# The aggregation stage of a two-layer graph network, rewritten as fixed periods with six groups in flight

## Chip, cores and metric

One NeuronCore of a Trainium2 chip runs the whole program. The metric is the device time of one execution in microseconds (us), where less is better. The kernel before takes 3269.19 us (median of 3 runs, 3266.0 to 3271.73).

## What is computed

Two layers of message passing over 50,000 nodes and 25,000 edges sorted by destination. The stage that the change touches is the end of the first layer: the softmax weights of the edges (`ex`) multiply the messages (`h`), rows with one destination are summed, the sum is divided by the sum of the weights, projected, added to the node's own row, and normalised.

```python
ex = jnp.exp(a - amax[dst])
den = jax.ops.segment_sum(ex, dst, num_segments=n)
alpha = ex / (den[dst] + 1e-16)
...
agg = jax.ops.segment_sum(alpha * h, dst, num_segments=n)
agg_s = agg[:, :, :AS_].reshape(n, H * AS_)
agg_v = agg[:, :, AS_:].reshape(n, H * AV, 3)
out = node + jnp.concatenate([agg_s @ Wps, jnp.einsum('ncx,cd->ndx', agg_v, Wpv).reshape(n, CV * 3)], axis=-1)
...
x = _layernorm(x + <that layer>, axis=-1)
```

## The kernel before

The program is a row of stages, each a loop of its own with a barrier between them. The first (0 to about 1650 us) computes messages and gates for the edges and all node rows without an edge. A short one computes the maxima of the softmax. The **aggregation stage** (lines 942 to 1161, from 1703 to 2395 us) is the one that changes. The last stage (2407 us to the end) is the second layer.

The aggregation stage handles 50 groups of 512 edges, each four tiles of 128 edges. A turn of its hardware loop (25 turns, index `i`) has two groups, `u` = 0 and 1, and every buffer exists twice, once for each `u`. For one group:

- SyncE's queue (SP) loads four arrays, `hh`, `dcol_i`, `dnext` and `dline` (lines 979 to 982), and later `xd` (line 986).
- VectorE (DVE) scales the messages into `e` (helper `by_head`, line 1097) and compares destinations into `sel` (line 1117).
- TensorE (PE) sums by destination. For each tile it runs a first product `sel` x `e` (line 1033) and a second product `sel` x the sums of the tile before (line 1035), which carries an open destination on. ScalarE (ACT) copies the sums out of PSUM into `agg` (line 1065). The four tiles are a serial chain: second product, copy, second product, copy.
- DVE divides: `den`, `rden`, then `nrm_s` and `nrm_v` (lines 1121 to 1097), and computes the target row `tgt` (line 1129).
- PE transposes `nrm_s` and `nrm_v` (lines 1041 and 1044), ACT copies them to `Ts` and `Tv` (lines 1069 and 1071), PE projects with 16 small products (lines 1052 and 1053).
- DVE adds the residual `uu` (line 1136), takes the statistics `st`, `mv`, `q` (lines 1142 to 1150), GpSimd (POOL) takes the root `r` (line 1001), DVE computes `shift` and `tidx` (lines 1153 and 1156).
- ACT scales `uu` into `x1d` (line 1077, four instructions) and issues the store to `x1_dst` from its own queue (line 1081). POOL scatters `x1d` with four indirect DMAs (line 1007).

The order on each engine comes from the helper `staggered` (line 62). A group has 22 numbered steps; each engine's code names the steps in which it works (`if k == 12:` and so on), a new group of one `u` starts every 11 steps, and the second `u` runs 5.5 steps behind. Each engine executes its instructions strictly in that order and waits on counting semaphores. PSUM banks are split by `u`: banks 4u and 4u+1 for the sums, 4u+2 and 4u+3 first for the transposes and then for the projection.

Of the kernel before, what the change touches and what calls it, by code (L numbers as in the profile page):

```python
# [10 lines left out]
P = 128  # L11
# [4 lines left out]
TG = 4  # L16
# [45 lines left out]
def staggered(eng, iters, period, depth, step):  # L62
# [20 lines left out]
    for i in range(iters, iters + behind):  # L83
        turn(i)

# [26 lines left out]
def new(i, u):  # L112

    return 2 * i + u + 2
# [25 lines left out]
def build(nc, x, given, records, edge_ids, dst_grid, next_grid, before_mask, weights, vectors, ident, head_mask, out):  # L140
# [14 lines left out]
    with ExitStack() as top:  # L155
# [786 lines left out]
        with ExitStack() as ctx:  # L942
            sem = sem_in(ctx)
            stages = ["e_ex", "e_sb", "sel_sb", "agg_ps", "agg_sb", "den_sb", "rden_sb", "nrm_sb", "T_s", "T_v", "Ts_sb",
                      "Tv_sb", "p_ps", "u_ready", "bn", "mv", "q", "rstd", "shift", "x1_ready", "tidx_f", "tgt", "idx_ready", "prime"]
# [3 lines left out]
            primed_3 = sem("primed_3")  # L949

            with nc.Block() as block:
# [20 lines left out]
                @block.sync  # L972
                def _(sp):
                    def step(i, u, k):
                        if k == 0:
                            g1 = bass.ds(2 * i + u, 1)
                            wait_old(sp, s3["e_sb"], i, u)
                            wait_old(sp, s3["sel_sb"], i, u)
                            sp.dma_start(hh[u][:].rearrange(flat), h_rows[g1].rearrange(group)).then_inc(ld3[u], 16)
                            sp.dma_start(dcol_i[u][:].rearrange("p s t -> p (s t)"), dst_cols[g1].rearrange(group)).then_inc(ld3[u], 16)  # L980
                            sp.dma_start(dnext[u][:], dst_next[g1].rearrange(group)).then_inc(ld3[u], 16)
                            sp.dma_start(dline[u][:], dst_line[bass.ds(i, 1), u * GROUP:(u + 1) * GROUP].broadcast_to([P, GROUP])
                                         ).then_inc(ld3[u], 16)
                        if k == 8:
                            wait_old(sp, s3["u_ready"], i, u)
                            sp.dma_start(xd[u][:].rearrange(flat), xd_rows[bass.ds(2 * i + u, 1)].rearrange(group)).then_inc(xd3[u], 16)
# [5 lines left out]
                    staggered(sp, ITERS, 11, 22, step)  # L992
                    for u in range(2):
                        sp.wait_ge(st3[u], 16 * ITERS + 16)

                @block.gpsimd
                def _(pool):
                    def step(i, u, k):
                        if k == 15:
                            pool.wait_ge(s3["q"], new(i, u))  # L1000
                            pool.tensor_tensor(r[u][:], q[u][:], half[:, 0:TG], ALU.pow).then_inc(s3["rstd"], 1)
                        if k == 20:
                            pool.wait_ge(s3["idx_ready"], new(i, u))
                            pool.wait_ge(s3["x1_ready"], new(i, u))
                            pool.sem_inc(go, 1)
                            for t in range(TG):
                                pool.indirect_dma_start(out=x1, in_=x1d[u][:, t, :], in_offset=None,  # L1007
                                                        out_offset=bass.IndirectOffsetOnAxis(ap=tidx[u][:, t:t + 1], axis=0),
                                                        bounds_check=NP - 1, oob_is_err=False).then_inc(sc3[u], 16)
# [4 lines left out]
                    staggered(pool, ITERS, 11, 22, step)  # L1014
# [3 lines left out]
                @block.tensor  # L1018
                def _(pe):
                    def step(i, u, k):  # L1020
                        if 6 <= k < 6 + TG:

                            t = k - 6
                            n = 8 * i + 4 * u + t
                            o = psum[4 * u + t % 2][:, 0:AGG]
                            prev = agg[u][:, t - 1, :] if t else agg[1 - u][:, TG - 1, :]
                            if t == 0:
                                pe.wait_ge(s3["e_sb"], new(i, u))
                                pe.wait_ge(s3["sel_sb"], new(i, u))
                                wait_old(pe, s3["nrm_sb"], i, u)  # L1030
                            if t >= 2:
                                pe.wait_ge(s3["agg_sb"], n)
                            pe.matmul(o, sel[u][:, 0, t, :], e[u][:, t, :], start=True, stop=False)  # L1033
                            pe.wait_ge(s3["agg_sb"], n + 1)
                            pe.matmul(o, sel[u][:, 1, t, :], prev, start=False, stop=True).then_inc(s3["agg_ps"], 1)  # L1035
                        if k == 12:
                            pe.wait_ge(s3["nrm_sb"], new(i, u))
                            wait_old(pe, s3["u_ready"], i, u)
                            pe.sem_inc(go, 1)
                            for m in range(2):  # L1040
                                last = pe.transpose(psum[4 * u + 2][:, m * P:(m + 1) * P], nrm_s[u][:, 2 * m * CS:(2 * m + 2) * CS], id_sb[:])
                            last.then_inc(s3["T_s"], 1)
                            for t in range(TG):
                                last = pe.transpose(psum[4 * u + 3][0:96, t * P:(t + 1) * P], nrm_v[u][:, t, :], id_sb[:])
                            last.then_inc(s3["T_v"], 1)
                        if k == 14:
                            pe.wait_ge(s3["Ts_sb"], new(i, u))
                            pe.wait_ge(s3["Tv_sb"], new(i, u))
                            for t in range(TG):
                                o = psum[4 * u + 2 + t // 2][:, (t % 2) * D:(t % 2 + 1) * D]  # L1050
                                ee = slice(t * P, (t + 1) * P)
                                pe.matmul(o[:, 0:CS], Ts[u][:, t // 2 * P:(t // 2 + 1) * P], W(f"proj_s{t % 2}"), start=True, stop=False, skip_group_check=True)
                                last = pe.matmul(o[:, CS:D], Tv[u][:, ee], W("proj_v"), start=False, stop=True, skip_group_check=True)  # L1053
                            last.then_inc(s3["p_ps"], 1)

                    pe.wait_ge(primed_3, 1)
                    staggered(pe, ITERS, 11, 22, step)

                @block.scalar
                def _(act):  # L1060
                    def step(i, u, k):
                        if 6 <= k < 6 + TG:
                            t = k - 6
                            act.wait_ge(s3["agg_ps"], 8 * i + 4 * u + t + 2)
                            nc.scalar.activation(agg[u][:, t, :], psum[4 * u + t % 2][:, 0:AGG], ACT.Copy).then_inc(s3["agg_sb"], 1)  # L1065
# [545 lines left out]
```

## Time and profile before

| | value |
|---|---|
| median of 3 runs | 3269.19 us |
| the profiled execution, its own time | 3266.72 us |
| its span on the page | 3264.9 us |
| mean granted TensorE clock of it | 0.828 of full |
| PE, DVE, ACT, POOL busy | 80%, 64%, 46%, 46% |
| aggregation stage | 1702.85 to 2395.31 us |

The page gives busy time per engine over the whole span, so it mixes the stages. The strip of 40 slices shows them apart (one slice is 81.6 us), and the clock that TensorE was granted stands in tenths of full speed. Full speed is 2.4 GHz, the lower level 1.2 GHz. The views by window and the timeline are in us from the start of the span; a timeline row with x2 or x4 stands for that many instructions in a row of one kind.

### The profile page before, as it was taken

How to read it: one execution, taken by the hardware profiler on the slowest of the kernel's cores; microseconds unless marked ns; L12 is line 12 of the kernel's file. 1: busy time of each engine (PE TensorE's matmuls, PEld its weight loads, DVE VectorE, ACT ScalarE, POOL GpSimd, SP SyncE). 2: the span in 40 equal slices, each digit the busy share in tenths (PEclk: the TensorE clock that was granted, in tenths of full speed). 3: DMA queues.
4: the chain of work that ended last, by engine and by line, in shares of the span. 5: the costliest groups of instructions: out<-in, count | busy, mean ns of one | idle time of the engine just before them, and what ended most of it. 6: DMA issues, size and time to landing. Idle time of an engine off the chain costs nothing. (4 is left out here: it accounts for less than half of the span.)

```text
span 3264.9 us, 51793 instructions
## 1 busy us (share of the span) xinstructions
PE 2622.7 (80%) x13118; PEld 1916.0 (59%) x13118; DVE 2095.3 (64%) x6509; ACT 1497.9 (46%) x3212; POOL 1488.7 (46%) x1382
## 2 busy tenths in 40 slices
PE   1878878887887888888836777777749999999996
PEld 1546545555554655555525666666637777777774
DVE  2777877777777787787745444444426666666664
ACT  1655665665665566566513222222214444444442
POOL 3544544554454454455303333333335555555554
PEclk9888998998898899899856555555569999999998
DMA  5444544444454454445513333333234444444443
GB/s 171 134 141 129 155 133 140 147 147 136 137 156 133 134 159 135 132 146 151 115 46 113 102 111 108 111 112 113 98 88 118 123 127 129 130 130 131 131 131 67
DMA packets 263809, 412.18 MB, mean 126 GB/s; under 512 B 90418, under 2 KB 106456, under 8 KB 263554
## 3 DMA queue, kind: packets, MB, share of 16 engines
q1 hardware_dynamic: 171298, 239.85, 25.2%
q0 software_dynamic: 49280, 73.66, 9.5%
q10 hardware_dynamic: 43200, 98.32, 7.7%
q8 instruction: 11, 0.18, 0.0%
q14 instruction: 20, 0.16, 0.0%
HBM read 274.14 MB, written 152.10 MB: 131 GB/s over the span
## 5 line engine op out<-in xcount | busy, mean ns | idle before, releaser
L542 PE MATMUL banks<-r,w_sb 80*96 80x512 f32 (+1 forms) x500 | 289.7, 700 | 202.2 <-DVE p_s L706 200.2
L526 POOL TENSOR_TENSOR r<-q,half 128x4 f32<-128x4 f32 x100 | 113.4, 1134 | 551.2 <-DVE q L830 550.6
L1007 POOL DMA_INDIRECT x<-x1d,tidx x200 | 197.3, 986 | 312.2 <-ACT x1d L1077 264.5
L542 PEld LDWEIGHTS banks<-r,w_sb 80*96 80x96 f32 (+1 forms) x500 | 89.1, 191 | 352.5 <-DVE p_s L706 244.7
L502 POOL DMA_INDIRECT xg<-in_x,sidx x208 | 208.5, 1002 | 152.5 <-DVE z L738 58.4
L1136 DVE SCALAR_TENSOR_TENSOR uu<-xd,banks 128x320 f32<-128x320 f32 x100 | 44.2, 484 | 318.1 <-PE banks L1053 318.1
L1244 POOL DMA_INDIRECT xg<-x,sidx x208 | 204.4, 982 | 71.6 <-issue 60.6
L502 POOL DMA_INDIRECT xg<-in_x,didx x208 | 204.6, 984 | 57.7 <-issue 57.7
L1260 POOL DMA_INDIRECT out_rows<-od,tidx x200 | 198.8, 994 | 66.1 <-issue 66.1
L1035 PE MATMUL banks<-agg,sel 128*128 128x164 f32 x400 | 162.3, 508 | 79.7 <-ACT agg L1065 79.2
L1065 ACT ACTIVATE agg<-banks 128x164 f32<-128x164 f32 x200 | 61.5, 308 | 341.0 <-PE banks L1035 311.8
L1376 ACT ACTIVATE agg<-banks 128x192 f32<-128x192 f32 x200 | 66.8, 334 | 307.8 <-PE banks L1333 307.8
L664 ACT ACTIVATE x1n<-xn,shift,r 128x160 f32<-128x160 f32 x400 | 175.1, 511 | 67.5 <-DVE shift L802 66.5
L509 POOL TENSOR_TENSOR rstd<-ssq,half 128x16 f32<-128x16 f32 x50 | 145.0, 2900 | 100.2 <-DVE ssq L730 100.1
L1278 PE MATMUL banks<-hid,w_sb 128*128 128x512 f32 (+1 forms) x400 | 187.8, 592 | 0.0
L687 ACT ACTIVATE outn<-un,shift,r 128x160 f32<-128x160 f32 x400 | 175.1, 511 | 18.9 <-DVE shift L833 18.3
L1035 PEld LDWEIGHTS banks<-agg,sel 128*128 128x128 f32 x400 | 108.0, 315 | 113.1 <-ACT agg L1065 113.1
L609 PE MATMUL banks<-w_sb,Ts 128*128 128x96 f32 x800 | 160.9, 284 | 7.1 <-ACT Tv L674 7.1
L1254 POOL TENSOR_TENSOR r<-q,half 128x4 f32<-128x4 f32 x50 | 54.9, 1098 | 244.3 <-DVE q L1462 244.3
L610 PE MATMUL banks<-w_sb,Tv 96*128 96x96 f32 x800 | 161.6, 285 | 0.0
L609 PEld LDWEIGHTS banks<-w_sb,Ts 128*128 128x128 f32 x800 | 130.8, 201 | 52.1 <-ACT Ts L672 35.4
L1033 PE MATMUL banks<-e,sel 128*128 128x164 f32 x400 | 149.8, 477 | 13.2 <-DVE sel L1117 13.2
(233 smaller groups left out, 7794.6 us busy)
## 6 DMA issues: line engine op xcount, KB each, us to landing
ybc<-edge_rows SPq DMA_DIRECT2D x250, 192.0 KB, 4.5
ybc<-edge_rows SPq DMA_DIRECT2D x150, 256.0 KB, 4.0
xn<-in_x SPq DMA_DIRECT2D x100, 320.0 KB, 3.8
x<-x1n ACTq DMA_DIRECT2D x100, 320.0 KB, 3.1
out_rows<-outn ACTq DMA_DIRECT2D x100, 320.0 KB, 2.8
dline<-dst_line SPq DMA_DIRECT2D x100, 256.0 KB, 3.6
xd_rows<-xg SPq DMA_DIRECT2D x50, 320.0 KB, 2.2
h_rows<-h_sb ACTq DMA_DIRECT2D x50, 320.0 KB, 2.3
```

The source lines that it names most:

```text
L502: pool.indirect_dma_start(out=xg[u][:, side * TG + t, :], out_offset=None, in_=x, in_offset=bass.IndirectOffsetOnAxis(ap=idx[:, t:t + 1], ...
L542: last = pe.matmul(E(u, bank)[0:w.shape[1], 0:GROUP], w, rhs, start=(n == 0), stop=(n == len(mms) - 1))
L609: pe.matmul(o[:, 0:96], Ts[u][:, e], W("self_s"), start=True, stop=False, skip_group_check=True)
L610: last = pe.matmul(o[:, 96:192], Tv[u][:, e], W("self_v"), start=False, stop=True, skip_group_check=True)
L664: last = nc.scalar.activation(x1n[u][:, t, :], xn[u][:, t, :], ACT.Identity, scale=r1[u][:, t:t + 1], bias=shift1[u][:, t:t + 1])
L687: last = nc.scalar.activation(outn[u][:, t, :], un[u][:, t, :], ACT.Identity, scale=r2_[u][:, t:t + 1], bias=shift2[u][:, t:t + 1])
L1007: pool.indirect_dma_start(out=x1, in_=x1d[u][:, t, :], in_offset=None, out_offset=bass.IndirectOffsetOnAxis(ap=tidx[u][:, t:t + 1], axis=0 ...
L1033: pe.matmul(o, sel[u][:, 0, t, :], e[u][:, t, :], start=True, stop=False)
L1035: pe.matmul(o, sel[u][:, 1, t, :], prev, start=False, stop=True).then_inc(s3["agg_ps"], 1)
L1244: pool.indirect_dma_start(out=xg[u][:, t, :], out_offset=None, in_=x1, in_offset=bass.IndirectOffsetOnAxis(ap=sidx[u][:, t:t + 1], axis=0) ...
L1260: pool.indirect_dma_start(out=out, in_=od[u][:, t, :], in_offset=None, out_offset=bass.IndirectOffsetOnAxis(ap=tidx[u][:, t:t + 1], axis=0 ...
L1278: pe.matmul(B(u, bank)[0:w.shape[1], 0:GROUP], w, rhs, start=True, stop=True).then_inc(s4[done], 1)
```

## The change

Only the aggregation stage changes. `staggered` is replaced there by a new helper `halves`, whose body is written out for two half turns ("periods") in each turn of the hardware loop. In the period of a group number g, each engine does a fixed list of parts, each for a group a fixed number of periods back: LOAD 0, SELECT 1, TILES_3 2, PROJECT 3, SUM 4, SCALE 5. So six groups are in flight, still with two buffers of everything. The lists are

- SP: load, `xd` load of the group 3 back, store of `x1d` of the group 5 back (this store moves from ACT's queue to SP's).
- PE: tile 0 of the group 2 back; transposes of the group 3 back; tiles 1 and 2; projection of the group 3 back; tile 3.
- ACT: copy of tile 0; copies of the transposes; copy of tile 1; scaling of the group 5 back; copies of tiles 2 and 3.
- DVE: division (3 back), residual and statistics (4 back), `e` and `sel` (1 back), `shift` and `tidx` (4 back), `tgt` (2 back).
- POOL: root (4 back), scatter (5 back).

PSUM is no longer split by `u`: sums in banks 0 and 1, transposes in 2 and 3, projection in 4 and 5. The waits that guard a bank then refer to the group just before (`wait_before`) instead of two groups before. ACT no longer waits for its own scaling before a store. The computation and the number of instructions per group on the engines stay as they were. The diff, cut:

```diff
+def halves(eng, iters, behind, half):
+    late = (behind + 1) // 2
+    def turn(i):
+        for u in range(2):
+            half(i, u)
+    for i in range(late + 1):
+        turn(i)
+    with eng.Fori(late + 1, iters) as i:
+        turn(i)
+    for i in range(iters, iters + late):
+        turn(i)
+
+def in_turn(i, u):
+    def at(behind, part, *more):
+        v = u - behind
+        if not isinstance(i, int) or 0 <= i + v // 2 < ITERS:
+            part(i + v // 2, v % 2, *more)
+    return at
+
+def wait_before(eng, sem, i, u):
+    eng.wait_ge(sem, 2 * i + u + 1)
...
+            LOAD, SELECT, TILES_3, PROJECT, SUM, SCALE = range(6)
...
+                    def store_x1(i, u):
+                        sp.wait_ge(s3["x1_ready"], new(i, u))
+                        sp.dma_start(x1_dst[bass.ds(2 * i + u, 1)].rearrange(group), x1d[u][:].rearrange(flat)).then_inc(st3[u], 16)
+                    def period(i, u):
+                        at = in_turn(i, u)
+                        at(LOAD, load)
+                        at(PROJECT, load_x)
+                        at(SCALE, store_x1)
...
-                            o = psum[4 * u + t % 2][:, 0:AGG]
-                                wait_old(pe, s3["nrm_sb"], i, u)
-                            wait_old(pe, s3["u_ready"], i, u)
...
+                        o = psum[t % 2][:, 0:AGG]
+                        if not isinstance(n, int) or n >= 2:
+                            pe.wait_ge(s3["agg_sb"], n)
...
+                    def turned(i, u):
+                        pe.wait_ge(s3["nrm_sb"], new(i, u))
+                        wait_before(pe, s3["Ts_sb"], i, u)
+                        wait_before(pe, s3["Tv_sb"], i, u)
...
+                    def project(i, u):
+                        wait_before(pe, s3["u_ready"], i, u)
+                        pe.wait_ge(s3["Ts_sb"], new(i, u))
+                        pe.wait_ge(s3["Tv_sb"], new(i, u))
+                        for t in range(TG):
+                            o = psum[4 + t // 2][:, (t % 2) * D:(t % 2 + 1) * D]
...
+                    def period(i, u):
+                        at = in_turn(i, u)
+                        at(TILES_3, tile, 0)
+                        at(PROJECT, turned)
+                        at(TILES_3, tile, 1)
+                        at(TILES_3, tile, 2)
+                        at(PROJECT, project)
+                        at(TILES_3, tile, 3)
...
-                            act.wait_ge(s3["x1_ready"], new(i, u))
-                            act.dma_start(x1_dst[bass.ds(2 * i + u, 1)].rearrange(group), x1d[u][:].rearrange(flat)
-                                          ).then_inc(st3[u], 16)
...
+                    def period(i, u):
+                        at = in_turn(i, u)
+                        at(TILES_3, tile, 0)
+                        at(PROJECT, turned)
+                        at(TILES_3, tile, 1)
+                        at(SCALE, scale)
+                        at(TILES_3, tile, 2)
+                        at(TILES_3, tile, 3)
...
+                    def period(i, u):
+                        at = in_turn(i, u)
+                        at(PROJECT, normalise)
+                        at(SUM, residual)
+                        at(SELECT, select)
+                        at(SUM, shifted)
+                        at(TILES_3, target)
```

## Rows read from the trace of the kernel before

**Rows 1.** The page: granted clock in 40 slices, tenths of full speed

```profile
PEclk9888998998898899899856555555569999999998
```

**Rows 2.** Busy us by window: engines in order, then granted clock, DMA share, GB/s

```profile
1800.00:1850.00 50.00, 34.84 (x133) 30.43 (x132) 25.95 (x116) 15.07 (x39) 16.03 (x18) 0.50 0.33 104
...
2450.00:2500.00 50.00, 49.16 (x297) 37.88 (x296) 32.53 (x85) 21.34 (x51) 28.96 (x27) 1.00 0.44 115
```

**Rows 3.** Who waited for whom, 1702 to 2397 us: total us, times, longest

```profile
PE banks L1041 <- DVE nrm_v L1097: 108.6, 50, 3.1
```

**Rows 4.** Timeline, two groups on the lower clock: start, us, engine, line

```profile
1998.94 0.31 ACT L1065 ACTIVATE agg<-banks 128x164 f32<-128x164 f32 x1 [0.61 <-ACT x1d L1077]
...
1999.30 0.92 PE L1035 MATMUL banks<-agg,sel 128*128 128x164 f32 x2 [1.61 <-ACT agg L1065]
...
2000.00 0.53 PE L1052 MATMUL banks<-w_sb,Ts 128*128 128x64 f32 x2
...
2003.36 0.81 PE L1033 MATMUL banks<-e,sel 128*128 128x164 f32 x2
...
2005.11 0.92 PE L1035 MATMUL banks<-agg,sel 128*128 128x164 f32 x2
...
2006.07 0.31 ACT L1065 ACTIVATE agg<-banks 128x164 f32<-128x164 f32 x1 [1.01 <-PE banks L1035]
...
2006.61 0.17 DVE L1121 TENSOR_SCALAR den<-agg 128x16 f32<-128x16 f32 x1 [0.33 <-ACT agg L1065]
...
2008.28 0.66 PE L1041 MATMUL banks<-id_sb,nrm_s 128*128 128x128 f32 x2 [2.25 <-DVE nrm_v L1097]
...
2009.58 0.76 PE L1033 MATMUL banks<-e,sel 128*128 128x164 f32 x2
2009.64 1.22 DVE L1117 TENSOR_TENSOR sel<-dline,dcol_i 128x1024 f32<-128x1024 int32 x1
...
2010.13 0.75 PE L1035 MATMUL banks<-agg,sel 128*128 128x164 f32 x2
2010.32 1.74 ACT L1077 ACTIVATE x1d<-uu,shift,r 128x160 f32<-128x160 f32 x4
...
2012.94 1.03 POOL L1007 DMA_INDIRECT x<-x1d,tidx  x1 [5.55 <-ACT x1d L1077]
2013.06 0.91 PE L1035 MATMUL banks<-agg,sel 128*128 128x164 f32 x2 [1.63 <-ACT agg L1065]
```

**Rows 5.** Timeline, residual and statistics on DVE

```profile
1990.16 0.89 DVE L1136 SCALAR_TENSOR_TENSOR uu<-xd,banks 128x320 f32<-128x320 f32 x2 [6.68 <-PE banks L1053]
...
1992.65 0.17 DVE L1150 TENSOR_SCALAR q<-mv 128x4 f32<-128x4 f32 x1
```

**Rows 6.** Timeline, a group early in the stage on the full clock

```profile
1725.66 0.55 PE L1035 MATMUL banks<-agg,sel 128*128 128x164 f32 x2
...
1726.24 0.31 ACT L1065 ACTIVATE agg<-banks 128x164 f32<-128x164 f32 x1 [0.63 <-PE banks L1035]
...
1728.94 0.41 PE L1041 MATMUL banks<-id_sb,nrm_s 128*128 128x128 f32 x2 [2.73 <-DVE nrm_v L1097]
```

**Rows 7.** Busy us by window where the clock rises and falls (columns as in rows 2)

```profile
564.00:572.00 8.00, 8.00 (x31) 6.45 (x31) 4.70 (x12) 4.51 (x12) 0.00 (x0) 0.61 0.21 82
...
1724.00:1732.00 8.00, 3.77 (x26) 3.05 (x25) 6.55 (x29) 3.18 (x8) 1.02 (x1) 1.00 0.39 117
1732.00:1740.00 8.00, 5.45 (x26) 4.78 (x26) 3.85 (x19) 1.29 (x5) 5.09 (x5) 0.64 0.39 126
```

**Rows 8.** All second products of the sums (line 1035), ns min/median/max, first and last start

```profile
L1035 PE MATMUL banks<-agg,sel x400: 302/481/642, 1714.4 to 2373.4; 128*128 128x164 f32 x134
```

**Rows 9.** Groups by line, the root on POOL: busy us, mean ns of one

```profile
L1001 POOL TENSOR_TENSOR r<-q,half 128x4 f32<-128x4 f32 x50 | 51.7, 1034 | 128.2 <-DVE q L1150 128.2
```

**Rows 10.** The scatters of line 1007 and the landing of their transfers

```profile
L1007 POOL DMA_INDIRECT x<-x1d,tidx x200: 967/972/1090, 1733.0 to 2394.3; - x100
...
DMA to landing us min/median/max: 2.1/2.3/4.1
```

More of the change, by code:

```diff
@@ L997, in _, with root, scatter @@
                 def _(pool):
[L998 to L1009, printed above, removed]
+                    def root(i, u):
+                        pool.wait_ge(s3["q"], new(i, u))
+                        pool.tensor_tensor(r[u][:], q[u][:], half[:, 0:TG], ALU.pow).then_inc(s3["rstd"], 1)
+                    def scatter(i, u):
+                        pool.wait_ge(s3["idx_ready"], new(i, u))
+                        pool.wait_ge(s3["x1_ready"], new(i, u))
+                        pool.sem_inc(go, 1)
+                        for t in range(TG):
+                            pool.indirect_dma_start(out=x1, in_=x1d[u][:, t, :], in_offset=None,
+                                                    out_offset=bass.IndirectOffsetOnAxis(ap=tidx[u][:, t:t + 1], axis=0),
+                                                    bounds_check=NP - 1, oob_is_err=False).then_inc(sc3[u], 16)
+                    def period(i, u):
+                        at = in_turn(i, u)
+                        at(SUM, root)
+                        at(SCALE, scatter)
                     pool.wait_ge(primed_3, 1)
@@ new lines, in turned @@
+                    def turned(i, u):
+                        pe.wait_ge(s3["nrm_sb"], new(i, u))
+                        wait_before(pe, s3["Ts_sb"], i, u)
+                        wait_before(pe, s3["Tv_sb"], i, u)
+                        pe.sem_inc(go, 1)
+                        for m in range(2):
+                            last = pe.transpose(psum[2][:, m * P:(m + 1) * P], nrm_s[u][:, 2 * m * CS:(2 * m + 2) * CS], id_sb[:])
+                        last.then_inc(s3["T_s"], 1)
+                        for t in range(TG):
+                            last = pe.transpose(psum[3][0:96, t * P:(t + 1) * P], nrm_v[u][:, t, :], id_sb[:])
+                        last.then_inc(s3["T_v"], 1)
@@ new lines, in scale @@
+                    def scale(i, u):
+                        act.wait_ge(s3["shift"], new(i, u))
+                        act.wait_ge(st3[u], 16 * i + 16)
+                        act.wait_ge(sc3[u], 64 * i + 16)
+                        for t in range(TG):
+                            last = nc.scalar.activation(x1d[u][:, t, :], uu[u][:, t, :], ACT.Identity,
+                                                        scale=r[u][:, t:t + 1], bias=shift[u][:, t:t + 1])
+                        last.then_inc(s3["x1_ready"], 1)
```

221 lines of the change are left out of this document (100 added, 121 removed).

## Prediction

> **What bounds the kernel now.** I read the strip of the granted clock first. It is 8 to 10 tenths nearly everywhere, except in slices 21 to 30, where it is 5 or 6 [rows 1]. Those slices are the aggregation stage and its edges. The windows say the same: here PE is busy 34.8 of 50 us (70%) on the half clock, DVE 52%, ACT 30%, POOL 32%, and the DMA share is 0.33; in the last stage PE is busy 49.2 of 50 us on the full clock [rows 2]. So nothing in this stage is saturated. It is a loop of waits, paced by TensorE at 1.2 GHz.
>
> The timeline shows the loop. The same second product starts at 1999.30 and again at 2013.06, so a group costs 13.76 us [rows 4]. In it PE stops twice. It waits 2.25 us at 2008.28 for `nrm_v`, with nothing queued that could run (108.6 us over the 50 groups, about 2.2 us each) [rows 3, 4], and 1.63 us at 2013.06, because ACT's copy of a sum stands behind the scaling [rows 4]. PE's own issue is the rest. From the first to the last second product the stage takes 2373.4 - 1714.4 = 659.0 us, or 13.25 us for each of 49.75 group steps; the first few groups were quicker because they ran on the full clock [rows 6, 8].
>
> **The sum.** The change keeps every instruction and alters order, banks and one queue. The head of the stage (first loads, first selection) and its tail (from the last sum to the last scatter, 2373.4 to 2395.3 [rows 8, 10]) are dependency chains that no order shortens; I leave them at their cost. What changes is 49.75 periods T, so the gain is 659.0 - 49.75 T.
>
> T on the half clock. Pieces [rows 4]:
> - One product of the sums occupies PE for 2010.13 - 2009.58 = 0.55 us, a tile for 1.10.
> - Second product to the start of its copy: 2006.07 - 2005.11 = 0.96. Copy to the next second product: 1999.30 - 1998.94 = 0.36. Copy to `den`: 2006.61 - 2006.07 = 0.54. `den` to the transposes: 2008.28 - 2006.61 = 1.67. The six transposes: 2009.58 - 2008.28 = 1.30.
> - Projection: 2003.36 - 2000.00 = 3.36, say 3.4.
>
> From tile 3's second product of one period to the next: copy 0.96, `den` 0.54, division 1.67 (3.17 us; tile 0 of the next group fits in it, where PE used to stand empty), transposes 1.30 (4.47), first product 0.55 (5.02), tile 1's second product to its copy 0.96 (5.98), 0.36 to tile 2's second product (6.34), which issues 0.55 (6.89), projection 3.4 (10.29), first product of tile 3 0.55. T = 10.84 us. ACT's scaling of 1.74 us [rows 4] starts at 6.3 and ends at 8.0, well before tile 3's second product needs the copy behind it: the 1.63 us wait is gone, hidden by the projection. The wait for `nrm_v` shrinks to about 1.3 us. PE is then at work 4.4 + 1.3 + 3.4 = 9.1 of 10.84 us, 84% instead of 70%.
>
> T on the full clock. PE's pieces halve, the others stay: second product to copy 1726.24 - 1725.66 = 0.58, and the transposes start 2.70 us after that copy, `q` among it [rows 6]; half of 1.30 is 0.65. So 0.58 + 0.54 + 1.67 + 0.65 + 0.28 + 0.58 + 0.36 + 0.28 + 1.75 (projection) + 0.28 = 7.0 us. Here the cover is thin. The copy of tile 2 starts after 4.6 + 1.74 = 6.4 and is usable at 6.7, against 7.0: scaling is hidden by 0.3 us, and if that goes, each us costs 50. Three other loops lie close:
> - DVE works back to back: 2006.61 to 2010.86 for division, `tgt`, `shift`, `tidx`, `e` and `sel` (4.25 us) [rows 4], and 1990.16 to 1992.82 for residual and statistics (2.66 us) [rows 5]. Together 6.9 us.
> - POOL: from the end of scaling to the first scatter 2012.94 - (2010.32 + 1.74) = 0.88 [rows 4], four scatters at 0.97 us with 0.3 us of issue between them, 4.8 us [rows 10], the root 1.03 us [rows 9]. Together 6.7 us.
> - Buffers of the scatter: `shift` also waits until the scatter two groups back has landed. `den` to the end of scaling 5.3, then 0.88 + 4.8 + 2.3 us of landing [rows 10] + 0.2 = 13.5 us over two periods, 6.75 us each.
>
> With four loops at 6.7 to 7.0, jitter of one adds to the others; I take 7.2 us.
>
> The store of `x1d` goes to SP. It waits there for the scaling, late in the period (6.6 us on the full clock), and behind it stand the four loads of the next group, which then go out about when they would have been allowed anyway, since they wait for `sel` of the period. Selection uses them only one period later, over 5 us off. I cost it at nothing; without that cover it would be a landing per group, 2.3 us if it is like the scatters' [rows 10]. ACT loses the wait for its own scaling and one DMA issue. The Trainium skill (DMA: Bandwidth & Descriptors, Issuing engines are not separate DMA queues) says that transfers from all issuing engines share the same 16 DMA engines, so that moving one only moves the issue time; by it this part brings no bandwidth and the sum is the same. The bytes per group are unchanged, so the DMA share of 0.33 at 13.8 us becomes about 0.63 at 7.2 us [rows 2], high but not full. The new guards on shared PSUM banks wait for copies that are over by 5.3 us of the period and for a residual that is over by 4.2 us, both ahead of their use: nothing, on either clock.
>
> **Which clock.** This decides more than all the waits. The rows show a rise where PE had been busy 8.00 of 8 us on the half clock, and a fall just after a window with 3.77 of 8 us busy on the full clock [rows 7]. On the half clock the new period is dense for 9 of 10.8 us with one gap of 1.3 us: I expect it to rise within the first groups. On the full clock PE does 4.6 us of work per 7.2 us, 64%, with one gap of about 1.4 us. That is between the 47% that lost the clock and the 98% of the last stage that keeps it [rows 2, 7], so I expect it to hold mostly and to fall now and then. I take 10 of 50 steps on the half clock: 10 x 10.84 + 39.75 x 7.2 = 394.6 us. Gain 659.0 - 394.6 = 264 us. The profiled execution took 3266.7 us (span 3264.9), 2.5 us under the median of 3269.2. 3266.7 - 264 + 2.5 = **3005 us**.
>
> **Rivals.**
> 1. The clock never rises in the stage. For it: in the old order it sat at 0.50 for most of the stage although PE had dense stretches of several us. Against it: 84% busy instead of 70%. 49.75 x 10.84 = 539 us, gain 120, **3149 us**.
> 2. The clock swings, half of the groups on either level: 25 x 10.84 + 24.75 x 7.2 = 449 us, gain 210, **3059 us**. For it: 64% busy on the full clock may be too little again and again; the first groups before did swing [rows 6, 7]. The Trainium skill (TensorE: Matmul & The Clock Gate, A second HAM failure mode: psum-queue depth-cycling) tells of a kernel whose clock swings because PE pauses briefly between groups of matmuls. By that rule this rival is the outcome.
> 3. Another loop becomes the bound at T = 8.5 to 10 us on the full clock, because DMA landings stretch at twice the rate, or DVE does not run back to back. With 9.5 us on all steps: 473 us, gain 186, **3083 us**; with some half-clock groups up to 3135.
> 4. Slower than before: the landing of the scatters. The loop over two periods is 11.2 us plus the landing. It passes the old pace (2 x 13.25) once landing takes over 15.3 us; at 20 us T is 15.6 and the time 3269 + 49.75 x 2.35 = **3386 us**. Against it: the longest landing seen is 4.1 us [rows 10].
>
> That the change does nothing would need the new order to be broken up by a wait I misjudged; it would show as T near 13 and I count it with rival 4.
>
> **How the numbers follow.** Forecast (clock mostly full, 2960 to 3030) 0.55; rival 2 (3030 to 3075) 0.17; rival 3 (to 3135) 0.12; rival 1 0.11; rival 4 and no effect 0.05. The lower end is every step at 7.05 us: 351 us, gain 308, 2961. The range that leaves out rivals 1 and 4 is 2960 to 3135. A measurement of this kernel tells about 0.2% (6.5 us) from no change. Faster by more than that: 0.95. Within: 0.02. Slower: 0.03.
>
> **What would show it.** The distance between the same instruction of two groups, 7.2 us where the granted clock is full and 10.8 where it is half; the wait of PE for `nrm_v` at 1.3 to 1.4 us per group and hardly any for ACT's copies before tile 3; the clock of the stage's windows at 0.8 or above with PE at 65%; the DMA share near 0.6; the other stages unchanged. It is wrong if the clock stays at 0.50, if DVE or POOL shows long idle times behind a DMA landing, or if the last stage changes.

## The result, and the profile after

The changed kernel takes 2988.52 us (median of 4 runs, 2985.91 to 2993.03) against 3269.18 us before: a ratio of 0.914, interval 0.913 to 0.916. Its profiled execution took 2985.91 us (span 2984.1), 280.8 us less than the profiled execution before. 3005 us was forecast.

The page of the changed kernel, its strip of the granted clock [rows 1 before]. A slice is now 74.6 us, and slices 24 to 28 are the inside of the aggregation stage:

```profile
PEclk9898898998899898899988599999699999999998
```

The clock in the stage reads 9 where it read 5. The 5 and the 6 that are left are its two edges, slices 23 and 29, where TensorE has little to do.

Busy us by window of the changed kernel, two in the stage and one in the last stage (columns as in [rows 2]):

```profile
1800.00:1850.00 50.00, 35.78 (x240) 31.03 (x239) 43.97 (x188) 23.50 (x63) 36.60 (x33) 0.96 0.61 190
...
2000.00:2050.00 50.00, 36.29 (x247) 31.53 (x247) 43.45 (x186) 23.21 (x62) 35.56 (x33) 0.97 0.64 198
2150.00:2200.00 50.00, 49.15 (x297) 37.89 (x296) 29.49 (x70) 18.66 (x44) 21.85 (x20) 1.00 0.40 113
```

In 50 us the stage now runs 240 matmuls rather than 133, and VectorE, 52% busy before, is 88% busy. It, and no longer TensorE, is the fullest engine. The DMA share went from 0.33 to 0.61 and 0.64. The last stage reads as before: 49.15 of 50 us on the full clock.

The line of the second products in the changed kernel (it was line 1035, now 1081; columns as in [rows 8]):

```profile
L1081 PE MATMUL banks<-agg,sel x400: 302/303/642, 1712.9 to 2091.4; 128*128 128x164 f32 x134
```

From the first to the last of them are 378.5 us against 659.0. The difference is 280.5 us, which is the whole gain. Per group step it is 378.5 / 49.75 = 7.61 us instead of 13.25.

Who waited for whom in the changed kernel, 1700 to 2130 us (total us, times, longest):

```profile
PE banks L1089 <- DVE nrm_v L1165: 69.7, 50, 2.2
...
PEld banks L1081 <- ACT agg L1125: 22.9, 66, 0.4
```

The second wait, of the second product for a copy, in the kernel before (columns as in [rows 3]):

```profile
PE banks L1035 <- ACT agg L1065: 79.2, 48, 2.4
```

TensorE's wait for `nrm_v` fell from 108.6 to 69.7 us in total [rows 3], 1.39 us per group. The wait for a copy behind the scaling, 1.63 us at 2013.06 before [rows 4] and 79.2 us in all, is gone: of it only the weight loads (PEld) ahead of the second products wait for a copy, never over 0.4 us.

VectorE's timeline over one period of the changed kernel, from `den` of one group to `den` of the next (start, us, engine, line):

```profile
1955.59 0.17 DVE L1175 TENSOR_SCALAR den<-agg 128x16 f32<-128x16 f32 x1 [0.34 <-issue]
...
1957.12 0.88 DVE L1188 SCALAR_TENSOR_TENSOR uu<-xd,banks 128x320 f32<-128x320 f32 x2
...
1959.20 0.39 DVE L1199 BATCH_NORM_AGGREGATE mv<-st 128x2 f32<-128x6 f32 x4 [0.16 <-DVE st L1194]
...
1959.94 0.19 DVE L1208 CAST dcol<-dcol_i 128x4 f32<-128x4 int32 x1
...
1961.36 1.21 DVE L1215 TENSOR_TENSOR sel<-dline,dcol_i 128x1024 f32<-128x1024 int32 x1
...
1962.49 0.15 DVE L1220 SCALAR_TENSOR_TENSOR shift<-mv,r 128x4 f32<-128x4 f32 x1
...
1962.94 0.17 DVE L1175 TENSOR_SCALAR den<-agg 128x16 f32<-128x16 f32 x1
```

It is 7.35 us long, and in it VectorE waits once, for 0.16 us. Division takes 1.53 (1955.59 to 1957.12), residual and statistics 2.82 (to 1959.94), `e` and `sel` 2.55 (to 1962.49), the rest 0.45.

GpSimd's timeline over three periods (same columns):

```profile
1929.25 1.03 POOL L1045 TENSOR_TENSOR r<-q,half 128x4 f32<-128x4 f32 x1 [0.55 <-DVE q L1202]
1931.17 1.67 POOL L1052 DMA_INDIRECT x<-x1d,tidx  x1 [0.88 <-ACT x1d L1139]
...
1936.75 1.05 POOL L1045 TENSOR_TENSOR r<-q,half 128x4 f32<-128x4 f32 x1
1939.10 1.03 POOL L1052 DMA_INDIRECT x<-x1d,tidx  x1 [1.29 <-issue]
...
1944.91 1.03 POOL L1045 TENSOR_TENSOR r<-q,half 128x4 f32<-128x4 f32 x1 [0.95 <-DVE q L1202]
...
1952.40 1.06 POOL L1045 TENSOR_TENSOR r<-q,half 128x4 f32<-128x4 f32 x1
1954.08 1.66 POOL L1052 DMA_INDIRECT x<-x1d,tidx  x1 [0.62 <-issue]
```

The root comes every 7.50, 8.16 and 7.49 us. Those of 7.5 are what a group costs on the full clock, 0.3 us over the forecast's 7.2. In the one of 8.16 TensorE lost the clock for a while. Windows of 8 us ahead of it and around it (columns as in [rows 2]), and some of TensorE's matmuls in them:

```profile
1924.00:1932.00 8.00, 5.39 (x38) 4.68 (x38) 6.80 (x30) 3.77 (x10) 5.65 (x6) 1.00 0.64 190
1932.00:1940.00 8.00, 6.69 (x38) 6.24 (x39) 7.10 (x32) 3.47 (x9) 5.71 (x6) 0.79 0.60 194
```

```profile
1926.82 0.41 PE L1089 MATMUL banks<-id_sb,nrm_s 128*128 128x128 f32 x2 [1.85 <-DVE nrm_v L1165]
...
1932.39 0.44 PE L1081 MATMUL banks<-agg,sel 128*128 128x164 f32 x2
1934.11 0.41 PE L1089 MATMUL banks<-id_sb,nrm_s 128*128 128x128 f32 x2 [1.28 <-DVE nrm_v L1165]
...
1935.43 0.75 PE L1081 MATMUL banks<-agg,sel 128*128 128x164 f32 x2
...
1936.58 0.92 PE L1081 MATMUL banks<-agg,sel 128*128 128x164 f32 x2
...
1939.74 0.44 PE L1081 MATMUL banks<-agg,sel 128*128 128x164 f32 x2
```

The same product takes 0.44 us, then 0.75 and 0.92, then 0.44 again. Here the clock fell after the 1.28 us gap at 1934.11 and was back before 1939.74, within one period, and the group paid 0.66 us for it. The gap by itself does not explain the fall: the one of 1.85 us a period earlier, at 1926.82, was longer, and the clock stayed at 1.00.

### The profile page after: what moved, and what is told of

It reads as the page before. It is cut to its first block and busy times, and to the rows that moved or that the text cites. A ratio compares the mean times of both kernels' runs of the same rounds, so it can differ in the third digit from the quotient of the medians.

```text
span 2984.1 us, 51896 instructions
## 1 busy us (share of the span) xinstructions
PE 2432.8 (82%) x13118; PEld 1744.4 (58%) x13118; DVE 2106.3 (71%) x6509; ACT 1493.6 (50%) x3212; POOL 1510.9 (51%) x1382
## 5 line engine op out<-in xcount | busy, mean ns | idle before, releaser
L1052 POOL DMA_INDIRECT x<-x1d,tidx x200 | 218.9, 1095 | 93.1 <-issue 70.2
L1523 DVE TENSOR_TENSOR gv<-gates,o_sb 128x192 f32<-128x192 f32 x100 | 33.6, 377 | 172.3 <-ACT gates L1461 172.3
L589 PE MATMUL banks<-id_sb,z 128*96 128x128 f32 (+1 forms) x600 | 76.7, 279 | 81.5 <-DVE z L771 81.5
L634 PEld LDWEIGHTS banks<-id_sb,x1n 128*128 128x128 f32 (+1 forms) x800 | 109.6, 156 | 50.6 <-issue 48.4
L808 DVE TENSOR_TENSOR uy<-banks,y_all 128x384 f32<-128x384 f32 x50 | 27.9, 557 | 149.8 <-ACT h_sb L684 149.8
L634 PE MATMUL banks<-id_sb,x1n 128*128 128x128 f32 (+1 forms) x800 | 125.5, 309 | 3.8 <-ACT x1n L697 3.8
```

The lines of the kernel that those rows point to most:

```text
L634: last = pe.transpose(psum[bank][0:width, t * P:(t + 1) * P], x1n[u][:, t, c:c + width], id_sb[:])
```

## The experiments

All are changes of a few lines. "Stage" is the time from the first to the last second product in the profiled execution, and "step" is that divided by 49.75. The ratio is that of the mean times. The runs on one chip shared their runs of the kernel before.

| run | chip | us, median (range) | ratio, interval | stage | step |
|---|---|---|---|---|---|
| after | first | 2988.52 (2985.91 to 2993.03) | 0.9143 (0.9128 to 0.9159) | 378.5 | 7.61 |
| b_fill | A | 3164.80 (3158.61 to 3168.06) | 0.9680 (0.9664 to 0.9697) | 558.3 | 11.22 |
| a_fill | A | 2979.67 (2974.94 to 2988.50) | 0.9124 (0.9103 to 0.9145) | 371.6 | 7.47 |
| a_bn2 | A | 2981.05 (2977.09 to 2991.02) | 0.9134 (0.9114 to 0.9153) | 372.8 | 7.49 |
| a_scat3 | A | 2978.70 (2978.14 to 2979.89) | 0.9116 (0.9100 to 0.9131) | 376.2 | 7.56 |
| a_actstore | B | 2998.53 (2990.18 to 2999.46) | 0.9169 (0.9154 to 0.9185) | 386.5 | 7.77 |
| a_cont | B | 2989.93 (2986.77 to 2992.82) | 0.9151 (0.9138 to 0.9163) | 376.6 | 7.57 |
| a_bn2_scat3 | B | 2967.96 (2962.20 to 2970.50) | 0.9077 (0.9063 to 0.9090) | 367.5 | 7.39 |
| a_cont_light | B | 2958.46 (2955.20 to 2966.49) | 0.9056 (0.9039 to 0.9073) | 357.3 | 7.18 |
| a_again | C | 2989.56 (2987.07 to 2992.42) | 0.9155 (0.9142 to 0.9167) | 378.2 | 7.60 |
| a_fill_again | C | 2983.63 (2978.92 to 2984.31) | 0.9128 (0.9116 to 0.9141) | 373.2 | 7.50 |
| a_selfirst | C | 2995.99 (2987.83 to 2996.91) | 0.9166 (0.9152 to 0.9179) | 386.7 | 7.77 |
| a_fill_sel | C | 2986.15 (2984.89 to 2992.01) | 0.9148 (0.9135 to 0.9161) | 377.4 | 7.59 |

### b_fill: the old order with the clock held up

How much of the gain is only the clock? This is the kernel before, with extra matmuls in TensorE's two idle places. They write a free part of a bank that is in use, three of them between the two products of a running sum, and the kernel then no longer computes the reference's output.

```diff
+                    def filler(bank, n):
+                        for _ in range(n):
+                            pe.matmul(psum[bank][:, 256:384], id_sb[:], id_sb[:], start=True, stop=True, skip_group_check=True)
...
+                            if t == 1:
+                                filler(4 * u + 1, 3)
...
+                            filler(4 * u, 5)
```

> The kernel before, in its old order, with eight extra matmuls per group (128 columns, into unused PSUM columns, never read) placed where TensorE stood idle: five ahead of the wait for nrm_v, three ahead of the wait for ACT's copy in tile 1. It asks how much of the gain is the clock alone. Theory (the clock decides most): the stage's granted clock rises above 0.9, a group falls from 13.25 to about 10.8 us (TensorE's pieces halve, the waits stay), total about 3269 - 49.75 x 2.45 = 3147 us. Rival A (the order does nearly all, the clock is only its witness): the clock rises but a group stays above 12.5 us, total above 3230. Rival B: the clock stays at 0.5 and the extra work lengthens a group by up to 1 us, total 3270 to 3320.

3164.80 us, 18 us from the 3147 expected of the clock with the old order's waits, and a gain of 103 us where the change gains 281. Windows of b_fill in the stage (columns as in [rows 2]):

```profile
1800.00:1850.00 50.00, 38.84 (x236) 36.04 (x237) 26.27 (x117) 16.00 (x43) 21.91 (x22) 0.83 0.39 121
...
2000.00:2050.00 50.00, 39.26 (x237) 36.27 (x236) 29.37 (x137) 16.17 (x43) 21.19 (x22) 0.82 0.44 139
```

TensorE's timeline in b_fill:

```profile
1991.39 0.41 PE L1048 MATMUL banks<-id_sb,nrm_s 128*128 128x128 f32 x2 [2.07 <-DVE nrm_v L1104]
...
1995.51 0.55 PE L1041 MATMUL banks<-agg,sel 128*128 128x164 f32 x2 [1.76 <-ACT agg L1072]
```

The clock rose from 0.50 to 0.82 and 0.83 in these windows (0.80 to 0.93 in those from 1750 to 2250 us), and both waits are still there at the full clock, 2.07 and 1.76 us. So the clock alone does not give the gain. From 659.0 to 558.3 us is the clock in the old order (100.7 us), and from there to the 371.6 of a_fill, the next experiment, is the order (186.7 us). The first part is too small and the second too large: the clock was not full, and the three extra matmuls in tile 1 are 0.83 us in front of its second product. The split also holds only in this sequence, clock first; the new order on a clock held low was not run.

### a_fill: the last half-clock spells taken away

```diff
+                    def filler(bank, n):
+                        for _ in range(n):
+                            pe.matmul(psum[bank][:, 256:384], id_sb[:], id_sb[:], start=True, stop=True, skip_group_check=True)
...
                     def turned(i, u):
+                        filler(6, 5)
                         pe.wait_ge(s3["nrm_sb"], new(i, u))
```

Bank 6 isn't used in this stage. The five matmuls stand between tile 0 and the wait for `nrm_v`.

> The changed kernel with five extra matmuls per group (128 columns, into a PSUM bank that nothing reads) ahead of the transposes' wait for nrm_v. It asks what the short spells on the half clock cost. In the changed kernel a group takes 7.5 us on the full clock and 8.1 to 8.2 us where a spell of 3.4 us falls in. Theory: the spells vanish, about a dozen groups gain 0.65 us each, the stage gets 5 to 9 us shorter, total 2980 to 2984. Rival: the spells are free because VectorE and POOL pace the stage anyway, total 2988 as the changed kernel.

2979.67 us. A window of a_fill (columns as in [rows 2]):

```profile
2000.00:2050.00 50.00, 42.30 (x316) 38.23 (x316) 44.75 (x189) 24.03 (x65) 36.63 (x33) 1.00 0.64 197
```

The clock is 1.00 in all windows of 50 us from 1750 to 2050 us, and the step is 7.47 us. That is the changed order on the full clock with nothing but the five matmuls added, and the spells cost 378.5 - 371.6 = 6.9 us. Repeated beside the unaltered changed kernel on chip C:

> The changed kernel again, unaltered, on the same chip as the three runs beside it, so that differences of 0.3% can be read. Expected: 2986 to 2993 us.

> The changed kernel with five extra matmuls per group before the transposes, a second time, beside the unaltered one on the same chip. If keeping the clock full is worth 5 to 9 us, it is again that much faster, 2977 to 2984; if the first difference was noise, it equals the unaltered one.

a_fill_again is 5.9 us faster than a_again, and no run of the one overlaps a run of the other. Its stage is 5.0 us shorter (373.2 against 378.2), so the spells cost 5 to 7 us. So this is the fastest version that computes the reference, 0.2% better than the change.

### a_bn2 and a_scat3: which engine makes the 7.5 us

a_bn2 takes statistics of two tiles of a group rather than four (the others keep a constant; the same cut stands at `bn_aggr`); a_scat3 scatters three tiles rather than four.

```diff
-                        for t in range(TG):
+                        for t in range(2):
```

```diff
-                        for t in range(TG):
+                        for t in range(3):
...
-                        act.wait_ge(sc3[u], 64 * i + 16)
+                        act.wait_ge(sc3[u], 48 * i + 16)
```

> The changed kernel with the statistics (bn_stats, bn_aggr) of two of the four tiles left out; the other two tiles' statistics are a constant. It takes about 0.7 us per group from VectorE, whose work is 7.35 us back to back in a group of 7.5. If VectorE alone paces the stage on the full clock, a group falls by 0.5 to 0.7 us, total 2954 to 2964. If POOL (root, 0.6 us, scatters of 1.97 + 1.28 + 1.28 + 0.97 us, in all 7.25 us) paces it as much, a group falls by 0.0 to 0.25 us, total 2976 to 2988. If the serial chain of sums and projection (7.0 us) is next, at most 0.5.

> The changed kernel with the scatter of the fourth tile of each group left out. It takes 1.28 us per group from POOL. If POOL paces the stage, a group falls from 7.6 to about 7.35 us (VectorE's sum), total about 2976. If VectorE paces it alone, nothing changes: 2986 to 2990.

a_bn2: 2981.05 us, stage 372.8 against 378.5. A window of it:

```profile
1900.00:1950.00 50.00, 40.53 (x236) 35.56 (x235) 38.34 (x157) 23.61 (x63) 29.48 (x30) 0.83 0.62 189
```

VectorE is relieved of 0.7 us per group (half of 1.00 and 0.39 us), and undisturbed groups come every 7.16 us, but the clock in this window is 0.83 (0.93 in the change): more spells ate part of the rest. The cut did not touch VectorE alone. GpSimd's scatters, 218.9 us in all in the change (mean 1.095 us), took 200.9 us here, as the first of a group was no longer stretched (of which below):

```profile
L1052 POOL DMA_INDIRECT x<-x1d,tidx x200 | 200.9, 1005 | 112.0 <-issue 89.4 <-DVE tidx L1223 11.8 <-ACT x1d L1139 10.8
```

a_scat3: 2978.70 us, nearer to what a bound on GpSimd would give than to one on VectorE alone; but of the 6.0 us between its profiled execution and that of the change (2979.89 and 2985.91) only 2.3 lie in the stage and 2.7 behind it (2111.1 - 2092.1 from the last sum to the last scatter, against 2113.1 - 2091.4), where one scatter is missing. So it is no proof that GpSimd paces the loop. Either cut gives 0.2 to 0.35 us on an undisturbed group, though they free 0.7 us of VectorE and 1.27 us of GpSimd. So neither engine is the bound by itself: another stands close behind each. The runs of a_bn2 (2977.09 to 2991.02) overlap those of the change, so for it this rests on the distances in the trace and not on the median.

### a_bn2_scat3: both cuts together

> The changed kernel with both cuts at once: statistics of two of four tiles left out on VectorE (a constant in their place), and the scatter of every fourth tile left out on POOL. Single cuts gave groups of 7.16 us (statistics) and 7.28 to 7.7 us (scatter) on the full clock against 7.5. If VectorE and POOL were all that paces the stage, both cuts would give about 6.6 us on the full clock, total near 2945. If the serial chain of sums, division and projection stands just behind them at 7.0 to 7.1 us, a group stays at 7.1: total 2968 to 2980, with half-clock spells as in the single cut.

2967.96 us, the step 7.39 with its spells. GpSimd's timeline, one group:

```profile
1934.34 1.03 POOL L1045 TENSOR_TENSOR r<-q,half 128x4 f32<-128x4 f32 x1 [1.23 <-DVE q L1202]
...
1941.38 1.04 POOL L1045 TENSOR_TENSOR r<-q,half 128x4 f32<-128x4 f32 x1 [0.89 <-DVE q L1202]
```

The distance is 7.04 us, with GpSimd now idle before each root. With both engines well under 7 us something still holds a group at 7.04 to 7.1. That is where the forecast put the serial chain of TensorE and ScalarE (7.0).

### a_cont and a_cont_light: that chain cut

On TensorE and ScalarE the four tiles run on before the projection, and the scaling comes last:

```diff
                         at(TILES_3, tile, 0)
-                        at(PROJECT, turned)
                         at(TILES_3, tile, 1)
                         at(TILES_3, tile, 2)
+                        at(PROJECT, turned)
+                        at(TILES_3, tile, 3)
                         at(PROJECT, project)
-                        at(TILES_3, tile, 3)
```

> The changed kernel with another order on TensorE and ACT inside the period: tiles 0, 1, 2, transposes, tile 3, projection; and on ACT the copies of tiles 0, 1, 2, of the transposes, of tile 3, then the scaling. By the same arithmetic as in the prediction this shortens the serial chain on TensorE and ACT from 7.0 to about 5.4 us on the full clock and from 10.8 to 9.6 us on the half clock. If VectorE and POOL pace the changed kernel (7.35 and 7.5 us), a group on the full clock stays at 7.3 to 7.5 us and only the groups with a half-clock spell get quicker (from 8.1 to about 7.5): total 2976 to 2984. If the serial chain paces it, a group falls below 7.0 us: total under 2960.

2989.93 us: a miss, no different from the change. Waits in the stage of a_cont (total us, times, longest):

```profile
ACT agg L1125 <- PE banks L1081: 195.3, 160, 13.3
...
DVE tidx L1223 <- DMA x<-x1d,tidx: 7.0, 14, 1.0
```

The scaling is later in the period, so the scatter starts and lands later. VectorE then waits 14 times for a landing, against 3 times and 0.7 us in all in the change. The clock is lower too: 0.86 to 0.92 in the windows of 50 us from 1750 to 2050 us, against 0.93 to 0.97 in the change. How much each of the two costs was not separated. a_cont_light puts the same order on top of both cuts.

> Both cuts (statistics of two tiles, scatter of the fourth tile) together with the other order on TensorE and ACT (tiles 0, 1, 2, transposes, tile 3, projection). If the serial chain is the third bound, at 7.0 us, this order lifts it to 5.4 us and a group falls to what VectorE and POOL then need, 6.5 to 6.8 us on the full clock: total 2940 to 2955. If something else (loads, landings of the scatters) holds it at 7.1, total 2965 to 2975.

2958.46 us, 3 us above the slow end of what was expected. Its stage is 10.2 us shorter than that of a_bn2_scat3 (357.3 against 367.5), but not because its groups are. `den` of the 6th and of the 46th group, first in a_bn2_scat3 and then in a_cont_light:

```profile
1755.71 0.22 DVE L1175 TENSOR_SCALAR den<-agg 128x16 f32<-128x16 f32 x1 [0.26 <-ACT agg L1125]
...
2049.44 0.17 DVE L1175 TENSOR_SCALAR den<-agg 128x16 f32<-128x16 f32 x1 [0.34 <-ACT agg L1125]
```

```profile
1753.22 0.17 DVE L1175 TENSOR_SCALAR den<-agg 128x16 f32<-128x16 f32 x1
...
2048.87 0.17 DVE L1175 TENSOR_SCALAR den<-agg 128x16 f32<-128x16 f32 x1 [0.34 <-ACT agg L1125]
```

The 40 periods between them take 293.7 us with the two cuts and 295.7 us with the new order on top, 7.34 and 7.39 us each. The 10.2 us lie in the first and above all in the last few groups. What VectorE waited for, 1700 to 2130 us (total us, times, longest), again a_bn2_scat3 first:

```profile
DVE den L1175 <- ACT agg L1125: 30.1, 28, 5.3
...
DVE tidx L1223 <- DMA x<-x1d,tidx: 4.0, 10, 0.6
```

```profile
DVE tidx L1223 <- DMA x<-x1d,tidx: 16.1, 20, 2.4
...
DVE den L1175 <- ACT agg L1125: 4.4, 6, 2.7
```

The new order did take away VectorE's wait for the chain (30.1 to 4.4 us), so the chain stands behind the two engines near 7.1 us. In its place came waits for the landing of the scatters two groups back (4.0 to 16.1 us), the buffer loop of rival 4 in small. The clock was a little lower as well (0.87 to 0.97 in the windows of 50 us from 1750 to 2050 us, against 0.94 to 1.00). In the middle of the stage nothing was gained, and the two causes were not separated.

### a_actstore: the store back on ScalarE's queue

```diff
-                        at(SCALE, store_x1)
...
+                        act.wait_ge(s3["x1_ready"], new(i, u))
+                        act.dma_start(x1_dst[bass.ds(2 * i + u, 1)].rearrange(group), x1d[u][:].rearrange(flat)
+                                      ).then_inc(st3[u], 16)
```

> The changed kernel with one part undone: the store of x1d is issued by ACT behind its scaling, with the wait for x1_ready, as in the kernel before. Theory of the prediction (moving the store to SP costs nothing, and gives back a wait and an issue on ACT that have 0.3 us of cover on the full clock): ACT's copy of tile 2 comes some 0.5 us later, a group gets 0.0 to 0.3 us slower, total 2988 to 3003. Rival (SP's queue pays for the move, since the loads stand behind the store): the undone part makes it faster, under 2984.

2998.53 us, stage 386.5. ScalarE's wait in it:

```profile
ACT agg L1124 <- ACT x1d L1138: 28.8, 47, 0.7
```

ScalarE waits for its own scaling 47 times, in front of the copy of tile 2. The stage is 8.0 us longer than the change's (8.3 against a_again), and the median 10.0 us (9.0); by the ratios it is 8.5 us (4.6), and one of the four runs, 2990.18, lies among those of the change. So the store on SyncE is worth some 5 to 10 us. Part of it may be the clock, 0.90 here in the windows from 1950 and from 2050 us where the change has 0.93 and 0.92.

### a_selfirst and a_fill_sel: the stretched scatter

In the change the first scatter of a group often takes 1.67 us rather than 1.03. GpSimd's and VectorE's rows of the change at one such place:

```profile
1946.83 1.67 POOL L1052 DMA_INDIRECT x<-x1d,tidx  x1 [0.88 <-ACT x1d L1139]
...
1946.38 1.22 DVE L1215 TENSOR_TENSOR sel<-dline,dcol_i 128x1024 f32<-128x1024 int32 x1
```

`sel` ran on until 1947.60, so 0.77 us of the scatter lay beside it, and the scatter is 0.64 us too long. The one at 1962.25 had 0.32 us beside `sel` (which ended at 1962.57) and took 1.22, 0.19 too long. a_selfirst computes `sel` ahead of `e`, away from the scatter:

```diff
+                        v.tensor_tensor(sel[u][:], dline[u][:].rearrange("p (t d) -> p t d", t=TG).unsqueeze(1).broadcast_to([P, 2, TG, P]),
+                                        dcol_i[u][:].unsqueeze(3).broadcast_to([P, 2, TG, P]), ALU.is_equal).then_inc(s3["sel_sb"], 1)
                         v.tensor_copy(dcol[u][:], dcol_i[u][:, 0, :])
...
                         v.tensor_copy(e[u][:, :, D:AGG], exg[u][:]).then_inc(s3["e_sb"], 1)
-                        v.tensor_tensor(sel[u][:], dline[u][:].rearrange("p (t d) -> p t d", t=TG).unsqueeze(1).broadcast_to([P, 2, TG, P]),
-                                        dcol_i[u][:].unsqueeze(3).broadcast_to([P, 2, TG, P]), ALU.is_equal).then_inc(s3["sel_sb"], 1)
```

> The changed kernel with the comparison for sel moved ahead of the other work of its part on VectorE (dcol, tidx_f, exg, e), so that it is over about 1.2 us earlier. In the changed kernel the first scatter of most groups takes 1.67 us instead of 1.03, while it runs beside the comparison and what follows it. If the comparison is what stretches it, the first scatter now takes 1.0 to 1.1 us and POOL's 7.5 us falls to VectorE's 7.35: total 2978 to 2986. If any VectorE work stretches it, its time stays above 1.5 us and the total at 2986 to 2993.

2995.99 us: a miss, slower than a_again by its median (2989.56) and in four of its five runs, though not clear of it by the intervals. All its scatters, then GpSimd's row at one place of it:

```profile
L1052 POOL DMA_INDIRECT x<-x1d,tidx x200: 967/972/1102, 1739.3 to 2122.5; - x100
```

```profile
1950.35 1.03 POOL L1052 DMA_INDIRECT x<-x1d,tidx  x1 [0.89 <-ACT x1d L1139]
```

VectorE's rows at that place, and all its copies of `exg` into `e`, which took 0.17 us at most in the change:

```profile
1951.00 0.37 DVE L1216 COPY e<-exg 128x16 f32<-128x16 f32 x1
1951.08 0.30 DVE L1220 SCALAR_TENSOR_TENSOR shift<-mv,r 128x4 f32<-128x4 f32 x1
1951.15 0.23 DVE L1223 CAST tidx<-tgt 128x4 int32<-128x4 f32 x1
```

```profile
L1216 DVE COPY e<-exg x50: 161/371/374, 1712.4 to 2092.4; 128x16 f32<-128x16 f32 x50
```

The stretch is gone (longest 1.10 us, against 1.68), so `sel` is what caused it. Now the other side pays: three small instructions of VectorE, 0.15 to 0.17 us long elsewhere, all end at 1951.37 or 1951.38, where the scatter ends (1950.35 + 1.03). That is 0.2 us per group, and the median of the copies says that more than half of the groups have it. From `den` at 1944.14 to `den` at 1951.64 VectorE then takes 7.50 us with the same one wait of 0.16 us, where it took 7.35. So taking the stretch off GpSimd gave nothing: undisturbed groups still come every 7.5 us, and that is now VectorE's own pace. The stage is 8.5 us longer than a_again's, of which the 29 groups with a copy of over 0.2 us make about 6 us by this estimate (29 x 0.2); the rest stays open. TensorE waited for `e` 32 times (36.0 us) here, and for `sel` 16 times (22.2 us) in the change.

> Both at once, the extra matmuls that hold the clock and the comparison ahead. If the two effects are separate, they add: 5 to 9 us and about 7 us, total 2970 to 2978. If POOL's stretched scatter is the same wherever the comparison stands, total as with the extra matmuls alone, 2977 to 2984.

2986.15 us, also a miss, and 2.5 us slower than a_fill_again: with the clock held up the order of `sel` doesn't help either.

## Why the prediction was right, and where not

**What bounds the kernel, and the one term that changes.** Right. The gain is 659.0 - 49.75 T with T = 7.61, 280.5 of 280.8 us. The tail after the last sum is 2113.1 + 0.97 - 2091.4 = 22.7 us (21.9 before), and the other stages didn't move.

**Two terms were mis-sized, in opposite directions.** The forecast took 10 steps at 10.84 and 39.75 at 7.2, 394.6 us, and the stage took 378.5:

- The full-clock step of 7.2 us was too low. It is 7.47 (a_fill), 0.27 x 49.75 = 13.4 us more. The main term behind it is VectorE's loop, put at 6.9 and now 7.35 us back to back. The old trace's pieces were 4.25 and 2.66; in the new order they are read as 1.53 + 2.82 + 2.55 + 0.45. GpSimd's 6.7 was too low too, by the 0.64 us of a first scatter beside `sel`. "Jitter of one adds to the others" was put at 0.2 us for loops of at most 7.0; it should have been 0.2 on top of loops of 7.3.
- The share of the half clock was right in kind and far too dear. It was put at 10 whole steps with 3.64 us lost in each, 36.4 us. It comes in spells shorter than a group: 0.66 us in the one shown, 6.9 us in all by a_fill (5.0 by the second pair). That is 29.5 us less. TensorE has slack on the full clock, so a short spell costs little; the forecast priced it as if all of a group ran on the low level.

13.4 - 29.5 = -16.1 us: the time came out lower than forecast by 16.5. That it landed 16.5 us off and not 30 is luck: two errors of opposite sign.

**T on the half clock** (10.84 us) was never seen, as no group ran on it from end to end. It stays untested.

**The waits.** 1.3 to 1.4 us for `nrm_v` was forecast, 1.39 came. The wait behind the scaling went, as forecast. The DMA share was to be near 0.6 and is 0.59 to 0.66 in the windows of 50 us from 1750 to 2050 us. TensorE was to be 65% busy and is 72 to 77% there (67% in the 8 us from 1924, wholly on the full clock): its work per group was put somewhat too low at 4.6 us, and since it doesn't pace the stage, that cost the forecast little. The new guards on the banks were put at nothing, and the first products (line 1079) wait for a copy once, 0.5 us. The landing that might have been in the way was not: VectorE waits for scatter landings 0.7 us in all, and ScalarE once, 4.8 us, for its last scaling, behind the last sum. The cover of the scaling, 0.3 us thin, held.

**The store on SyncE** was costed at nothing, and on SyncE's side it is nothing: VectorE waits for a load once in the stage, at its head. What it gives ScalarE was left out of the sum as a term of its own: a_actstore says 5 to 10 us. The Trainium skill (DMA: Bandwidth & Descriptors, Issuing engines are not separate DMA queues) says that transfers issued by different engines run on the same 16 DMA engines, so that only the issuing time is saved. The runs agree: the DMA share of the windows from 1750 to 2050 us is 0.59 to 0.65 with the store on ScalarE and 0.59 to 0.66 with it on SyncE. What ScalarE loses with the store is seen in its 28.8 us of waits for its own scaling; that these make the whole difference was argued and not shown.

**The rivals.** 1 (clock never rises, 3149): refuted, 0.96 and 0.97 in the windows. 2 (half of the groups on the low level, 3059): the clock does swing, but for parts of single groups. The Trainium skill (TensorE: Matmul & The Clock Gate, A second HAM failure mode: psum-queue depth-cycling) tells of a clock that swings because of brief pauses; the swing is seen here, in one place after a 1.28 us gap, but it costs 5 to 7 us and not the 91 us (25 x 3.64) of that rival. 3 (another loop at 8.5 to 10 us, 3083): VectorE's loop did overtake the chain, at 7.35. 4 (landing of the scatters, 3386): refuted, 0.7 us of VectorE's waiting in the change; landings come into play only with the other order, 7.0 us in a_cont and 16.1 in a_cont_light.

**What paces 7.5 us** is not one engine. VectorE (7.35), GpSimd with a stretched scatter (7.2 with the 0.62 us ahead of the first scatter at 1954.08, 7.5 with the 0.88 at 1931.17) and the chain of TensorE and ScalarE (7.0 to 7.1) lie close together. One cut gives 0.2 to 0.35 us per undisturbed group, two give 0.4 to 0.5, and the third added nothing in the middle of the stage, where waits for landings took the place of those for the chain. That VectorE and GpSimd hold each other at 7.5 rather than at the larger of their own times is argued from these runs; no run isolates it.

## What to carry to other kernels

Before costing a new order, add up each engine's instructions of one period with the gaps that they'll have in that order, because an engine at 52% can become the bound at once when the pace nearly doubles. When TensorE is not the bound, price a fall of its clock by how much of its slack it eats, not by the ratio of the clocks. Where several loops lie within some per cent of each other, work on one gives a part of its own size, and moving work in time can hand the cost to another engine, as `sel` did. Where a run is a few us faster, look where in the stage the difference lies before you name its cause: 10.2 us of a_cont_light's were not in the middle of the stage.

## What the hardware did that was not expected

- **An indirect DMA issued on GpSimd beside `sel` on VectorE stretches** from 1.03 to 1.67 us, by a little less than the two overlap (0.77 us of overlap for this one, 0.32 us for one of 1.22). In a_selfirst VectorE's small instructions end when the scatter ends.
- **The clock falls for a part of a group and comes back** within one period, after a gap of 1.28 us, TensorE having been busy 5.39 of the 8 us of the window ahead; a gap of 1.85 us within that window brought no fall. Five extra matmuls in every such gap kept it at 1.00 in the windows from 1750 to 2050 us.
